# Reordering the hand-over from attention to experts in a fused conv-attention and mixture kernel

### Which function is being tuned?

```python
def reference(x, ...):
    x = x + _L0_conv_ref(_gn(x), ...)               # layer 0
    t = _to_tokens(x)                               # (8, 1024, 256)
    t = t + _L1_attn_ref(_ln_t(t), Wk, Wq, Wv)      # causal softmax attention, one head of 256
    t = t + _L1_ffn_ref(_ln_t(t), ...)
    return _from_tokens(t, x)

def _ln_t(v, eps=1e-5):                             # LayerNorm over the 256 channels
    ...
def _L1_ffn_ref(x, Wr, br, W1, b1, ..., Wo, bo):
    feat = jnp.mean(x, axis=0)                      # mean over the 8 images: needs all of them
    w = jax.nn.softmax(feat @ Wr + br, axis=-1)     # router: 8 experts for each token
    h = relu(_bn(jnp.einsum('bfd,edh->bfeh', x, W1) + b1, ...))
    h = relu(_bn(jnp.einsum('bfeh,ehk->bfek', h, W2) + b2, ...))
    y = jnp.einsum('bfeh,ehd->bfed', h, Wo) + bo
    return jnp.einsum('bfed,fe->bfd', y, w)
```

### What does the change do?

Three moves, with no operation added or left out:

- SyncE issues the load of chunk 0 of image 0 (`load_first`: scale and shift rows, then the residual) ahead of the stores of image 6's rows and residual. The load of chunk 1 stays behind the stores.
- ScalarE runs the high part of the last softmax row and the activation after `hidden1(0, 0)` ahead of the upper half of image 7's second LayerNorm. Before, that LayerNorm came first.
- POOL normalises chunk 1 of image 0 behind both halves of image 7's second LayerNorm. Before, it did so ahead of them.

```diff
@@ attention, sync, body(b, last)
                 sp.wait_ge(ring_read[place(name)], earlier(name, b, first) + 1)
+            if last:
+                a.e.load_first(sp)
             store_rows(sp, b - 1)
             sp.dma_start(t2T[b - 1].rearrange("(k p) t -> p k t", p=128), xt2[:]).then_inc(xt2_out, 16)
             a.e.early_sync(sp, b)
@@ attention, scalar, body(b, first, last)
-                if last and i == NT - 1:
+                if last and i == NT:
+                    a.e.early_scalar(act)
                     act.wait_ge(rstd2_ready, 3 * B)
                     act.wait_ge(feat_added, B)
                     ln2_apply(B, range(NT // 2, NT), xn2_top)
-                if last and i == NT:
-                    a.e.early_scalar(act)
@@ experts, early_sync(sp, b)
         if b == B - 1:
-            a.handed_over(sp, 0)
-            sp.wait_ge(a.xn_ready, B)
-            load_x(sp, 0, 0)
             load_x(sp, 0, 1)
+
+    def load_first(sp):
+        a.handed_over(sp, 0)
+        sp.wait_ge(a.xn_ready, B)
+        load_x(sp, 0, 0)
@@ experts, early_gpsimd(pool, b) and gpsimd(pool)
             nc.gpsimd.tensor_tensor(flat(xlo[0]), flat(xnorm), flat(xhi[0]).bitcast(F32), ALU.subtract).then_inc(x_split, 1)
-            normalise(pool, 0, 1)
 
     def gpsimd(pool):
         def add_biases(b, c):
             nc.gpsimd.tensor_tensor(flat(res[c]), flat(res[c]), flat(bias[c]), ALU.add).then_inc(biased, 1)
 
+        normalise(pool, 0, 1)
         pool.wait_ge(bias_ready, 2)
```

More of the change, by code:

```diff
@@ L2193, in gpsimd @@
                 add_biases(b, c)
+    e.load_first = load_first
     e.early_sync, e.early_tensor, e.early_scalar, e.early_vector = early_sync, early_tensor, early_scalar, early_vector
```

### What does the profiler show before the change?

One profiled execution on the slowest core, in us unless ns is written; L12 is line 12 of the kernel. 1 busy time (PEld: TensorE's weight loads), 2 busy tenths in 40 slices (PEclk: granted clock), 3 DMA queues, 4 the chain that ended last, 5 costly groups with the idle time before them and its releaser, 6 DMA issues.

```text
span 2478.3 us, 36390 instructions
## 1 busy us (share of the span) xinstructions
PE 2433.9 (98%) x13326; PEld 1685.6 (68%) x13326; DVE 1849.5 (75%) x2772; ACT 1464.6 (59%) x2063; POOL 1001.1 (40%) x695
## 2 busy tenths in 40 slices
PE   8999999999999999999999899999999999999999
PEld 4444444444444444699899778888888888888887
DVE  5888888888888888777777567777666667777775
ACT  3676767676767676666666455555554555555554
POOL 3787777777777777323331301111111100111110
PEclk9999999999999999999999999999999999999999
DMA  7232323232323233244554340000000000000000
GB/s 251 52 79 66 88 66 88 67 87 67 87 68 86 69 86 92 68 66 98 67 92 82 52 111 26 26 26 26 26 26 26 26 26 26 17 17 19 26 26 17
DMA packets 117057, 149.91 MB, mean 60 GB/s; under 512 B 32768, under 2 KB 74120, under 8 KB 116624
## 3 DMA queue, kind: packets, MB, share of 16 engines
q1 hardware_dynamic: 116352, 146.87, 23.4%
q10 hardware_dynamic: 528, 0.72, 0.1%
HBM read 71.93 MB, written 25.26 MB: 39 GB/s over the span
## 4 chain that ended last, share of the span: by engine, by line
PE 88%; DVE 6%; issue 2%; DMA 1%; ACT 1%; POOL 1%; SPq 0%; DVEq 0%; another core or an unknown queue 0%; POOLq 0%; ACTq 0%
PE scores L445 10%; PE scores L1763 9%; PE scores L1764 9%; PE scores L1765 9%; PE pairC L458 8%; PE pairC L475 6%; PE pairD L379 3%; DVE l_prod L586 3%; PE pairC L1763 2%; PE pairC L1764 2%; PE pairC L1765 2%; PE pairD L1763 2%; PE pairD L1764 2%; PE pairD L1765 2%; PE pairD L388 2%; PE pairD L428 2%
## 5 line engine op out<-in xcount | busy, mean ns | idle before, releaser
L586 DVE TENSOR_TENSOR l_prod<-scores,l_window 128x1024 f32<-128x1024 f32 x512 | 613.4, 1217 | 141.7 <-PE scores L445 133.6
L799 ACT ACTIVATE l_absp<-l_prod 128x1024 f32<-128x1024 f32 x512 | 540.1, 1056 | 291.8 <-DVE l_prod L586 282.1
L445 PE MATMUL scores<-l_qst,l_kst 96*128 96x512 f32 x1024 | 381.0, 463 | 12.1 <-DVE l_prod L586 9.2
L1922 ACT ACTIVATE e_r<-scores,e_bn,e_rs 128x512 f32<-128x512 f32 x256 | 197.9, 779 | 276.6 <-PE scores L1765 276.5
L2153 POOL TENSOR_TENSOR e_xnorm<-e_res,e_scale 128x1024 f32<-128x1024 f32 x16 | 39.0, 2435 | 790.6 <-DMA e_res<-t2T_scratch 790.6
L445 PEld LDWEIGHTS scores<-l_qst,l_kst 96*128 96x128 f32 x1024 | 165.0, 190 | 271.3 <-issue 131.8
L915 POOL TENSOR_TENSOR l_absp<-l_absp,l_absp 128x1024 f32<-128x1024 f32 x126 | 297.9, 2385 | 13.7 <-ACT l_absp L799 13.3
L2029 DVE CAST e_h1hi<-e_r 128x512 fp32r<-128x512 f32 x256 | 144.2, 563 | 210.3 <-ACT e_r L1922 210.1
L1932 ACT ACTIVATE e_r<-scores,e_bn,e_rs 128x512 f32<-128x512 f32 x250 | 195.0, 781 | 138.2 <-PE scores L1765 136.7
L458 PE MATMUL pairC<-l_prod,l_v 128*32 128x512 f32 x2048 | 268.1, 595 | 0.5 <-ACT l_tA L803 0.5
L2056 DVE TENSOR_TENSOR e_r<-e_r,e_wbc 128x512 f32<-128x512 f32 x250 | 170.9, 690 | 86.4 <-ACT e_r L1932 86.2
(11 more groups left out here) (249 smaller groups left out, 4975.3 us busy)
## 6 DMA issues: line engine op xcount, KB each, us to landing
l_kst<-l_hi SPq DMA_DIRECT2D x248, 64.0 KB, 2.0
l_qst<-l_hi SPq DMA_DIRECT2D x248, 64.0 KB, 2.0
l_xo<-in_x SPq DMA_DIRECT2D x32, 256.0 KB, 3.0
x_scratch<-l_xo SPq DMA_DIRECT2D x32, 256.0 KB, 2.4
l_xa<-x_scratch SPq DMA_DIRECT2D x8, 1024.0 KB, 8.2
l_xr<-x_scratch SPq DMA_DIRECT2D x8, 1024.0 KB, 5.6
t2T_scratch<-l_xt SPq DMA_DIRECT2D x8, 1024.0 KB, 14.7
e_scale<-rows_scratch SPq DMA_DIRECT2D x16, 512.0 KB, 4.1
```

The source lines that it names most:

```text
L445: mm = nc.tensor.matmul(sc[j][:, s, :], kst[g][0:96, h, 128 * kt:128 * kt + 128], qst[c][0:96, h, :], start=True, stop=True)
L586: nc.vector.tensor_tensor(prod[2 * (S % 2) + j][:], sc[j][:], win[:, 4 * g + 2 * j:4 * g + 2 * j + 2, w0:w0 + QC], ALU.mult).then_inc(prod ...
L799: nc.scalar.activation(absp[S % ABS][j][:], prod[2 * (S % 2) + j][:], ACT.Abs).then_inc(abs_ready, 1)
L1922: nc.scalar.activation(r1[:, m, :], p1[m], ACT.Relu, bias=bn_[0][1][:, m, n:n + 1], scale=rs[0][:, m, n:n + 1]).then_inc(r1_ready, 1)
```

### What were the times without the change?

| what | before |
|---|---|
| median of three runs | 2480.55 us |
| profiled execution, its own time | 2480.11 us |
| its span | 2478.3 us |
| TensorE (PE) busy | 2433.9 us, 98% |
| VectorE (DVE) busy | 1849.5 us, 75% |
| ScalarE (ACT) busy | 1464.6 us, 59% |
| GpSimd (POOL) busy | 1001.1 us, 40% |
| PE's share of the chain that ended last | 88% |
| mean granted clock of PE | 0.994 |

### Faster or slower?

Run time stayed within half a per cent, down by 0.26%.

The changed kernel took 2474.8 us (median of ten runs, 2473.58 to 2479.87), the kernel before 2481.36 us (ten runs). The ratio is 0.9974, with a 95% interval of 0.9965 to 0.9984: 6.6 us, or 0.26%, faster.

The account below looks back on a forecast made before the run. TensorE was taken to bound the kernel, with only its idle time at the hand-over to win: about 12 us removed less about 3 us of new short waits gave 9 us, so 2471.5 us, range 2467.5 to 2476.5 us.

Parts of the forecast that it names:

- What bounds the kernel: Whole kernel: TensorE bounds it, so only its idle time at the hand-over, stops of 2.7 and 7.2 us, can be won.
- The load lands early: Chunk 0's load, ahead of the store, lands near 1375 us; its split is ready near 1384 us, removing TensorE's 2.7 us stop.
- The second stop is one of order: Last softmax row: its high part stands behind the LayerNorm, which waits for chunk 1's norm; moving both removes 7.2 us.
- Chunk 1's norm falls where POOL was idle and disturbs nothing: POOL behind the last LayerNorm: normalising chunk 1 falls in POOL's idle time, far ahead of its use; no cost was given.
- About 3 us come back as new short waits: At the hand-over: LayerNorm behind the first activation, its 2.37 us sum, and router's transposes held 1 to 2 us return about 3 us.
- The clock stays at its upper level: Product behind the second stop: matmuls run at 0.23 us instead of 0.43, some 9 matmuls and 2 us.
- The case named for a slower kernel: First five products: new waits drop the clock, 60 matmuls at 0.2 us more, 12 us lost against 9: 2483.5 us; chance 0.02.
- moves forward as a whole: Work behind the hand-over: it is the same as before and all moves earlier together; no separate size was given.

### Why was the prediction right, and which of its steps were wrong?

**The measured time lies in the predicted range.** The forecast was 2471.5 us, 9 us faster, with a range of 2467.5 to 2476.5; the kernel took 2474.8 us, 6.6 us faster than the runs beside it. The main cause of the gain is the earlier load: with the load of chunk 0 put ahead of the stores and nothing reordered, the kernel was 8.9 us faster. The sum came out partly by luck. Two of its steps fail: it gave the load 2.7 us and the reorderings most of the rest, and it took the move of chunk 1's norm to be free. The stretches below are from one profile of each kernel. "Hand-over" is the time from POOL's sum over images for image 6 to TensorE's first product of the third expert: 53.35 us before, 47.32 us after.

**What bounds the kernel: right.** TensorE's idle time at the hand-over was what could be won. Two stops, 2.7 us for the split of chunk 0 and 7.2 us for the last softmax row, are gone after the change. The expert stage behind keeps its pace: the stores of output are 65.2 to 65.3 us apart in both traces.

**The load lands early: right.** It was forecast to land near 1375 us and the split to be ready near 1384 us. After the change it took 5.1 us, where it had taken 16.5. On the time line of before (less the 3.05 us by which this profile was already late) POOL began to normalise at 1375.1 and ended the split at 1383.6 us; the work that was put at some 10 us took 8.4. The first expert's product began 2.9 us earlier.

**The second stop is one of order, so the reorderings win its 7.2 us: wrong.** The prediction gave the 2.7 us to the load and the 7.2 us to the two reorderings. The 7.2 us stop needed both the order and a late stream of POOL, and the lateness is what cost the time. Before the change, chunk 0's load took 16.5 us behind a 1 MB store; POOL waited for it; the load of chunk 1 is only issued when POOL has normalised chunk 0; and the last LayerNorm stands behind chunk 1's norm in POOL's stream. With the load alone put ahead of the stores, and no reordering, the kernel took 2470.74 us, 8.9 us faster than before (ratio 0.9964, interval 0.9952 to 0.9977), and the 7.2 us stop shrank to 1.9 us. Each reordering alone also ended that stop, but POOL was as late as before, and TensorE waited for its stream elsewhere: 2.3, 1.9 and 1.0 us with POOL's move, 3.0, 2.1 and 1.6 us with ScalarE's. In the medians POOL's move alone gave 2.4 us and ScalarE's 0.8 us, neither clear of zero.

**Chunk 1's norm falls where POOL was idle and disturbs nothing: wrong.** POOL was idle there, but VectorE was not. Two VectorE operations of the lower LayerNorm half took 4.91 us beside the norm, and 0.74 us before; with the norm made to wait until they were done, they took 0.73 us. The Trainium skill, page "SBUF — State Buffer", section "Who interferes with whom", says that VectorE and GpSimd share a pair of ports as an exclusive lock, and that, where an operation of each needs it, the one issued second blocks until the first has finished. The trace agrees: the first VectorE operation started 0.08 us after POOL's first and ended 0.15 us after it, and the second ended 0.15 us after POOL's second.

**"About 3 us come back as new short waits": mis-sized.** The forecast had 12 us removed (9.9 us of the two stops and 2 us from a higher clock), 3 back, and 9 left; the profile has 6.0 us at the hand-over, 5.3 us less idle time of TensorE and 0.8 us less busy time. The new waits were 4.9 us, not 3. ScalarE's reordering puts POOL's 2.37 us sum over images beside VectorE's subtraction for the first expert. That took 2.72 instead of 0.69 us, and TensorE waited 3.7 us for it; in the two kernels with one reordering alone, where the sum and the subtraction did not overlap, it waited 1.9 and 1.6 us, about 2.0 us less. For the lower half of the sum it waited 1.2 us, and 0.3 us where the norm did not collide, 0.9 us less. So some 2.9 of the 4.9 us come from the two collisions. With the load and ScalarE's reordering but no move on POOL, the first collision was there alone (2.72 us, hand-over 46.6 us); with the load and POOL's move, the second alone (4.90 us, 45.6 us); with neither the hand-over took 44.8 us.

**The clock stays at its upper level: half right.** The product that had run at 0.43 us a matmul ran at 0.23. But the clock fell to 1.2 GHz at the end of the new 3.7 us stop, and in the next product seven of the twelve matmuls ran at it, 0.43 us each. So 0.8 us less busy time were left of the 2 us. The case named for a slower kernel, a low clock through five products, did not come.

**Later work "moves forward as a whole": not in this profile.** The third expert began 6.0 us earlier, but the first store of output was issued only 3.3 us earlier. The 392 matmuls between the two took 3.45 us more busy time, at a mean granted clock of 0.91 against 0.94 before. From the first store on, both profiles run alike (967.8 and 967.9 us to the end).

**What stays open.** Why the clock fell in a product at 1421.9 us, 7.6 us after the last stop had ended, no run shows. Each kernel has one profile, and the one of the changed kernel was the slowest of its ten runs, with the lowest mean clock (0.993 for the whole kernel, against 0.994 to 0.996). The stretch from the third expert to the first store varied between 92.4 and 96.6 us among the eight kernels, and was longest where its clock was lowest (96.6 us at 0.89). So differences of 2 us between the kernels are not separated by the times, whose intervals overlap: that the load alone is faster than the whole change (2470.74 against 2474.8 us) is not shown by the times, and is argued from the profiles.

### What carries over to other kernels?

Before reordering engines around a stop, follow the waiting chain to its start: here an engine that waits for a load hands its delay to everything in its stream, and moving the load alone paid at least as much as moving the load and the work together. When work is moved into idle time of GpSimd, read what VectorE does in that same stretch, since an idle engine is not a free one if the two block each other. Judge a move by a kernel with that move alone, because a gain of the whole change hides a part that costs.

### What did the runs show that I had not expected?

The blocking does not depend on the size of the VectorE operation. The tiny operation that adds epsilon (128x4) took 0.17 us with POOL idle, 0.83 us beside POOL's cast in the kernel before, and 1.63 us beside the norm of chunk 1 in the kernel with the load alone: it started at 1391.39 us and ended at 1393.02, and POOL's operation ended at 1393.00. Nor is every VectorE operation held. The maximum over 128x256 scores, which reads its one tensor from the matmul banks (PSUM), took 0.42 us with POOL idle, after the change, and 0.42 us beside the norm, with the load alone. The batch statistics over 128x256, which read theirs from SBUF as the held operations do, took 0.43 us in both places.
